# A fused FFN, attention, FFN layer on eight cores: the layer norms of the FFN in steps 0, 2, 20 and 22 of a group, the down-projection's token tiles one step apart, and half as many residual buffers

## Chip, cores and metric

One Trainium2 chip, one program on all 8 of its cores. Each core handles one of four sequences from one of its two ends. The metric is device microseconds (us) of the slowest core. TensorE, VectorE, ScalarE, GpSimd and SyncE appear as PE, DVE, ACT, POOL and SP in rows of the profile.

## What is computed

The layer is x + 0.5·FFN(norm x), then x + attention(norm x), then the FFN once more, on x of 4 x 4096 x 1024 in float32. Only the FFN is touched by the change:

```python
def bit_linear(x, w):      # values of act_quant: 8-bit integers, of weight_quant: -1, 0, 1
    xq = x + jax.lax.stop_gradient(act_quant(x) - x)
    wq = w + jax.lax.stop_gradient(weight_quant(w) - w)
    return jnp.einsum('bsd,hd->bsh', xq, wq)
h = bit_linear(x, w1)                       # 1024 -> 4096
h = depthwise_conv1d(h.transpose(0, 2, 1), conv_w, conv_b)   # 3 taps along the tokens
h = jax.nn.silu(h.transpose(0, 2, 1))
return bit_linear(h, w2)                    # 4096 -> 1024
```

## The kernel before

`ffn` runs twice: as f1 on 4096 tokens (8 groups of 512), and as f2 on 2049 tokens (4 groups). Between the two lie the projections (p2) and the attention (p3). Each engine has its own loop over steps n, with 32 steps to a group and one step for each block of 128 of the 4096 hidden channels. G is n // 32, and "step 7" in this text is n % 32 = 7. Engines meet by semaphores alone, each keeps its written order, and a program wait holds up all that stands behind it.

In step n PE makes the up-projection of block n (`up_proj`, 8 matmuls of 512 columns, L689) into one of two halves of psM, once DVE has taken block n-2 from there (wait on hd). DVE makes H(n-1) from psM (L547), the two outer taps of the convolution (L526, L555), and the running maximum (L590). ACT makes the middle tap (L860), Silu (L880) and Abs (L850). When a group is through, its scales are computed (steps 3 and 4). In steps 4 to 19 DVE multiplies two blocks a step by them (L596, 128x1024) and ACT rounds them into yq one step later (L869). That is the requantisation.

The down-projection of the group before starts at step A = 6: `mm2_chunk(g, q)`, L646, one chunk of 2 hidden blocks a step for all four token tiles k (L658, 8 matmuls), 16 chunks for output columns 0 to 511 (half 0), and 16 more for the other columns (half 1). Each half opens with a matmul of 2 rows for each tile (L654), which waits until DVE has emptied that tile of psA. Once a half is through, at step 22 or at step 6 of the next group, DVE adds the four tiles to the residual in one burst (L516, into xres[0..3]). SP stores them (`store_res`, L349) and loads the next four (`load_res`, L341), and each load waits for the store from its buffer.

The layer norm and quantisation of the coming group is spread in the same loop: `ln_at` (L306) starts tile j at step 7·j, and gives it nine stages s = 0..8, one a step. Of these s = 0 (two BATCH_NORM_STATS2, L407), 1, 3 (L419, absolute maximum), 4 (three small ones, L425 to L434) and 5 (L445) are DVE's, 2 (L751), 5 (L758, writes q16), 7 (L768) and 8 (L786) are ACT's, and 7 also has 8 transposes and one small matmul on PE. There is one input tile xin. `load_x` (L326) for the next tile stands at s = 6 and waits for q16. In f2 only the last group (tiles 13 to 16) is normalised here; the others come from DRAM.

The last tile of f1, number 32, has 127 rows, as the tiles begin one token late (`rows_of`, L294).

Of the kernel before, what the change touches and what calls it, by code (L numbers as in the profile page):

```python
# [123 lines left out]
class Build:  # L124
# [76 lines left out]
    def ffn(self, ph, NG, NTOK, xsrc, xdst, pre, startup):  # L201
# [18 lines left out]

        o_uq = take(ND * P // 2)
        o_m, o_e1, o_y = take(512), take(P), take(YR * 512)
        o_yq, o_xr, o_s2 = take(NC * 256), take(4 * 512), take(512)
# [20 lines left out]
        small = ph.sb("small", [128, 160], F32)  # L244
        sm, k0 = {}, 0
        for k, n in [("bn6", 12), ("mv", 2), ("rs", 1), ("amx", 1), ("acol", 8), ("e1c", 8),
                     ("rec", 1), ("fcol", 1), ("a2", 4), ("e2", 8), ("rec2", 4), ("s2", 4),
                     ("carry", 2 * NC), ("wacc", NC), ("wtot", 2), ("wm", 2)]:
            sm[k] = small[:, k0:k0 + n]
            k0 += n  # L250
# [13 lines left out]
        xild = ph.sem("xild")  # L264
        xfd = ph.sems("xfd", 5) if startup else []
        base = 5 if startup else pre
        xrl, xsv = ph.sems("xrl", 4), ph.sems("xsv", 4)
# [23 lines left out]
        def landed(i):  # L291
            return xfd[i] if i < len(xfd) else xild
# [28 lines left out]
        LASTN = NS + A + 34  # L321

        with nc.Block() as blk:
            @blk.sync
            def _(sync):
                def load_x(i):  # L326
                    if i > pre and not (startup and i < 5):
                        sync.wait_ge(q16d.h, q16d.at(i - pre))
# [12 lines left out]
                def load_res(g, h, k):  # L341
                    m = 8 * g + 4 * h + k
                    if m >= 4:
                        sync.wait_ge(xsv[k].h, xsv[k].at(16 * (m // 4)))
                    t = 512 * g + 128 * k
                    sync.dma_start(out=xres[k], in_=xsrc[t:t + 128, 512 * h:512 * (h + 1)]
                                   ).then_inc(xrl[k].h, xrl[k].up(16))

                def store_res(g, h):  # L349
                    for k in range(4):  # L350
                        t = 512 * g + 128 * k
                        sync.wait_ge(xod.h, xod.at(8 * g + 4 * h + k + 1))
                        sync.dma_start(out=xdst[t:t + 128, 512 * h:512 * (h + 1)],
                                       in_=xres[k]).then_inc(xsv[k].h, xsv[k].up(16))
# [15 lines left out]
                for n in range(LASTN):  # L370
                    g, ct = divmod(n, 32)
                    if n % 32 == 0 and g + 1 < NG:
                        if g + 1 < PG:
                            load_u(g + 1)
                        else:
                            load_x(4 * g + 5)
                    for i, s in ln_at(n):
# [3 lines left out]
                    if o == 10 and 0 <= tg < NG:  # L381
                        if startup and tg == 0:
                            sync.wait_ge(ternd.h, ternd.at(2 * NC))
                        for k in range(4):
                            load_res(tg, 0, k)
                    if o == A + 17 and 0 <= tg < NG:
                        store_res(tg, 0)
                        for k in range(4):
                            load_res(tg, 1, k)
                    if o == A + 1 and 0 <= tg - 1 < NG:  # L390
                        store_res(tg - 1, 1)
# [4 lines left out]
            def _(vector):  # L396
# [3 lines left out]
                def ln(i, s):  # L400
                    r = rows_of(i)
                    if s == 0:
                        vector.wait_ge(landed(i).h,
                                       landed(i).at(16 if i < base else 16 * (i - base + 1)))
                        vwait()
                        for j in range(2):
                            vector.bn_stats(sm["bn6"][:r, 6 * j:6 * j + 6],  # L407
                                            xtile(i)[:r, 512 * j:512 * (j + 1)]
                                            ).then_inc(vs.h, vs.up())
                    elif s == 1:  # L410
                        vwait()
                        if i > pre:
                            vector.wait_ge(xcd.h, xcd.at(i - pre))
                            vector.wait_ge(rsd.h, rsd.at(i - pre))
                        vector.bn_aggr(sm["mv"][:r], sm["bn6"][:r, :12]
                                       ).then_inc(bnd.h, bnd.up())
                    elif s == 3:
                        vector.wait_ge(xcd.h, xcd.at(i - pre + 1))
                        vector.reduce_max(sm["amx"][:r, 0:1], xtile(i)[:r, :], axis=AX.X,  # L419
                                          apply_absolute_value=True).then_inc(vs.h, vs.up())  # L420
                    elif s == 4:
# [3 lines left out]
                        vector.tensor_scalar(sm["acol"][:r, k:k + 1], sm["amx"][:r, 0:1],  # L425
                                             sm["rs"][:r, 0:1], 1e-5, AL.mult, AL.max
                                             ).then_inc(vs.h, vs.up())
                        vwait()
                        vector.reciprocal(sm["rec"][:r, 0:1], sm["acol"][:r, k:k + 1]
                                          ).then_inc(vs.h, vs.up())  # L430
                        vwait()
                        if i > pre:
                            vector.wait_ge(q16d.h, q16d.at(i - pre))
                        vector.tensor_scalar(sm["fcol"][:r, 0:1], sm["rec"][:r, 0:1], -127.0,  # L434
                                             sm["rs"][:r, 0:1], AL.mult, AL.mult
# [68 lines left out]
                for n in range(LASTN):  # L504
# [4 lines left out]
                    for xg, h, at in ((tg, 0, A + 16), (tg - 1, 1, A)):  # L509
                        if o == at and 0 <= xg < NG:  # L510
                            vector.wait_ge(mm2d.h, mm2d.at(32 * xg + 16 * (h + 1)))
                            for k in range(4):
                                m = 8 * xg + 4 * h + k
                                vector.wait_ge(xrl[k].h, xrl[k].at(16 * (m // 4 + 1)))
                                c = 4 * (xg % 2) + k
                                vector.scalar_tensor_tensor(  # L516
                                    xres[k], psA[:, 512 * k:512 * (k + 1)],
                                    sm["e2"][:, c:c + 1], xres[k], AL.mult, AL.add
                                ).then_inc(xod.h, xod.up())
# [84 lines left out]
            def _(tensor):  # L604
# [41 lines left out]
                def mm2_chunk(g, q):  # L646

                    h, p = divmod(q, 16)
                    for k in range(4):
                        ps = psA[:, 512 * k:512 * (k + 1)]  # L650
                        if p == 0:
# [10 lines left out]
                    ins.then_inc(mm2d.h, mm2d.up())  # L662
# [52 lines left out]
                for n in range(LASTN):  # L715
# [23 lines left out]
                    for dg, q in ((tg, o - A), (tg - 1, o + 32 - A)):  # L739
                        if 0 <= dg < NG and 0 <= q < 32:  # L740
                            if q < 16:
                                tensor.wait_ge(rqd.h, rqd.at(16 * dg + q + 1))
                            mm2_chunk(dg, q)

            @blk.scalar
            def _(scalar):
                def ln(i, s):
                    r, c = rows_of(i), column(i)
                    if s == 2:
                        scalar.wait_ge(bnd.h, bnd.at(i - pre + 1))  # L750
                        scalar.activation(xtile(i)[:r, :], xtile(i)[:r, :], AF.Identity,  # L751
                                          bias=sm["mv"][:r, 0:1], scale=-1.0
                                          ).then_inc(xcd.h, xcd.up())
                    elif s == 5:
                        scalar.wait_ge(fcd.h, fcd.at(i - pre + 1))
                        if i > pre:
                            scalar.wait_ge(ltd.h, ltd.at(i - pre))
                        scalar.activation(q16[:r, :], xtile(i)[:r, :], AF.Identity, bias=1536.0,  # L758
                                          scale=sm["fcol"][:r, 0:1]
# [76 lines left out]
                for n in range(LASTN):  # L836
# [37 lines left out]
                    if 0 <= n - 2 < NS:  # L874
                        m = n - 2
                        scalar.wait_ge(t2d.h, t2d.at(m + 1))
                        if m >= YR:
                            og, oc = divmod(m - YR, 32)
                            scalar.wait_ge(rqd.h, rqd.at(16 * og + oc // 2 + 1))
                        scalar.activation(yslot(m), cv[m % 3][:, :], AF.Silu  # L880
# [5 lines left out]
            def _(gpsimd):  # L886
                def rstd(i):
                    r = rows_of(i)
                    gpsimd.wait_ge(bnd.h, bnd.at(i - pre + 1))
                    if i > pre:  # L890
# [968 lines left out]
```

## Time and profile before

| | us |
|---|---|
| median of 3 runs | 3239.28 (3203.57 to 3274.92) |
| profiled execution | 3201.57 |
| its span, slowest core (6) | 3199.8 |
| spans of the 8 cores | 3190.7 to 3199.8 |
| f1 from its first steps to the last down-projection | 152 to 1251 |
| f2, the same | 2680 to 3197 |
| PE busy / DVE busy / ACT busy | 2818.6 / 2221.9 / 2307.9 |

Busy time counts an engine's instructions, and where matmuls follow each other their modelled durations overlap, so step lengths are read here from one start to the next.

### The profile page before, as it was taken

What the parts mean: (1) busy time and instruction counts of PE and PEld (TensorE: products, weight loads), DVE (VectorE), ACT (ScalarE), POOL (GpSimd) and SP (SyncE); (2) the same over time, 40 slices, a digit from 0 to 9 for tenths busy, and PEclk for the clock granted to TensorE, in tenths of its full rate; (3) what the DMA queues carried; (4) which work ended last, traced back from release to release, by engine and by line L of the source; (5) the groups of instructions that cost most, each with busy time, mean ns of one, the idle gap of its engine ahead of it and who ended that gap; (6) DMA issues with size and microseconds to landing.
All of it is one profiled execution on the core that took longest, in us unless ns stands there. A gap on an engine that the chain in (4) does not pass through costs nothing. (4 is left out here: it accounts for less than half of the span.)

```text
span 3199.8 us, 55797 instructions; the slowest of 8 cores (3190.7 to 3199.8 us)
## 1 busy us (share of the span) xinstructions
PE 2818.6 (88%) x14456; PEld 1331.4 (42%) x14456; DVE 2221.9 (69%) x3415; ACT 2307.9 (72%) x3131; POOL 783.2 (24%) x911
## 2 busy tenths in 40 slices
PE   0466999999997996799989999999999997899998
PEld 0143444344342442344434444444444444443443
DVE  7889999998997882232135556666665656999893
ACT  2898776766765661434579999999999994767672
POOL 1123443533533210000021111111111111454220
PEclk9989999999998998899999999999999998999999
DMA  7700112211211123633244433333333432001101
GB/s 243 213 21 27 47 40 68 53 41 40 64 50 40 27 54 96 207 102 97 66 111 132 124 100 99 92 102 97 102 93 94 105 91 77 28 34 42 59 27 66
DMA packets 135516, 261.45 MB, mean 82 GB/s; under 512 B 29096, under 2 KB 63016, under 8 KB 135210
## 3 DMA queue, kind: packets, MB, share of 16 engines
q1 hardware_dynamic: 134054, 257.66, 28.5%
q8 instruction: 130, 2.13, 0.3%
q14 instruction: 176, 1.44, 0.2%
q10 hardware_dynamic: 1156, 0.22, 0.0%
HBM read 202.65 MB, written 55.17 MB: 81 GB/s over the span
## 5 line engine op out<-in xcount | busy, mean ns | idle before, releaser
L1733 ACT ACTIVATE p3et<-p3sc 128x820 bf16<-128x820 f32 (+1 forms) x1056 | 817.8, 884 | 25.2 <-DVE p3sc L1580 16.6
L1639 PE MATMUL p3av<-p3et,p3vx 128*128 128x410 bf16 (+1 forms) x2560 | 654.9, 337 | 34.3 <-DVE p3avs L1469 33.9
L1625 PE MATMUL p3sc<-p3qd,p3kd 128*128 128x410 bf16 (+1 forms) x2560 | 651.4, 335 | 15.2 <-DMA p3qd<-qscr 10.5
L658 PE MATMUL f1psA<-T,f1big 128*128 128x512 fp8e4 x2048 | 489.4, 381 | 12.9 <-ACT f1big L869 9.8
L860 ACT ACTIVATE f1cv<-f1H,cbsb,cwsb 128x512 f32<-128x512 f32 x256 | 207.8, 812 | 240.7 <-DVE f1H L547 231.1
L1580 DVE TENSOR_TENSOR p3sc<-p3sc,p3strip 128x410 f32<-128x410 f32 (+17 forms) x432 | 201.9, 467 | 248.2 <-PE p3sc L1625 237.4
L935 POOL COPY f1small<-f1H 128x2 f32<-128x2 f32 x224 | 235.3, 1051 | 520.5 <-DVE f1H L547 418.4
L1765 POOL COPY p3vx<-V 128x2048 bf16<-128x2048 bf16 x80 | 151.6, 1896 | 792.9 <-PE p3av L1639 792.7
L1639 PEld LDWEIGHTS p3av<-p3et,p3vx 128*128 128x128 bf16 x2560 | 240.4, 97 | 250.1 <-issue 67.2
L1625 PEld LDWEIGHTS p3sc<-p3qd,p3kd 128*128 128x128 bf16 x2560 | 216.5, 97 | 280.0 <-issue 168.7
L658 PEld LDWEIGHTS f1psA<-T,f1big 128*128 128x128 f16 x2048 | 190.0, 97 | 266.6 <-issue 62.8
L689 PE MATMUL f1psM<-f1big,T 128*128 128x512 bf16 x1024 | 242.8, 379 | 14.4 <-DVE f1H L547 13.3
L658 PE MATMUL f2psA<-T,f2big 128*128 128x512 fp8e4 x1024 | 240.4, 379 | 2.5 <-ACT f2big L869 1.4
L1471 DVE RECIPROCAL p3rr<-p3avs 64x410 f32<-64x410 f32 (+1 forms) x80 | 216.8, 2710 | 8.6 <-DVE p3avs L1469 0.5
L689 PE MATMUL f1psM<-f1uqT,T 128*128 128x512 bf16 x768 | 183.5, 381 | 10.1 <-DVE f1H L547 10.1
L526 DVE SCALAR_TENSOR_TENSOR f1cv<-f1H,cwsb,f1cv 128x512 f32<-128x512 f32 x256 | 189.5, 740 | 0.9 <-ACT f1cv L860 0.5
L555 DVE SCALAR_TENSOR_TENSOR f1cv<-f1H,cwsb,f1cv 128x512 f32<-128x512 f32 x256 | 189.5, 740 | 0.1
L590 DVE TENSOR_TENSOR f1big<-f1big,f1cv 128x512 f32<-128x512 f32 x248 | 170.8, 689 | 21.5 <-ACT f1cv L850 21.1
L860 ACT ACTIVATE f2cv<-f2H,cbsb,cwsb 128x512 f32<-128x512 f32 x128 | 104.1, 814 | 111.0 <-DVE f2H L547 89.0
L1730 ACT ACTIVATE p3et<-p3sc,p3small 128x820 bf16<-128x820 f32 (+1 forms) x208 | 182.3, 973 | 0.0
L850 ACT ACTIVATE f1cv<-f1big 128x512 f32<-128x512 f32 x256 | 159.8, 624 | 12.0 <-ACT f1big L880 0.7
L880 ACT ACTIVATE f1big<-f1cv 128x512 f32<-128x512 f32 x256 | 157.1, 614 | 0.8 <-DVE f1cv L555 0.7
(200 smaller groups left out, 4176.0 us busy)
## 6 DMA issues: line engine op xcount, KB each, us to landing
p3kd<-kscr SPq DMA_DIRECT2D x160, 256.0 KB, 4.0
f1big<-w SPq DMA_DIRECT2D x64, 512.0 KB, 7.0
p3strip<-sscr SPq DMA_DIRECT2D x64, 359.0 KB, 4.5
f1big<-x SPq DMA_DIRECT2D x64, 256.0 KB, 4.7
x1s<-f1big SPq DMA_DIRECT2D x64, 256.0 KB, 4.6
p2in<-x1s SPq DMA_DIRECT2D x32, 512.0 KB, 4.6
f1xin<-x SPq DMA_DIRECT2D x27, 512.0 KB
kscr<-p2st SPq DMA_DIRECT2D x64, 128.0 KB, 2.7
```

Of the source, the lines that this page charges most:

```text
L526: vector.scalar_tensor_tensor(cv[m % 3][:, :], H[m % 2][:, 0:512], self.cw[:, 3 * c:3 * c + 1], cv[m % 3][:, :], AL.mult, AL.add).then_inc ...
L555: vector.scalar_tensor_tensor(cv[m % 3][:, :], H[m % 2][:, 2:514], self.cw[:, 3 * c + 2:3 * c + 3], cv[m % 3][:, :], AL.mult, AL.add).then ...
L658: ins = tensor.matmul(ps, yq[:, 512 * c + 128 * k:512 * c + 128 * (k + 1)], T2[:, 1024 * c + 512 * h:1024 * c + 512 * (h + 1)], start=Fals ...
L689: ins = tensor.matmul(psM[:, 512 * (n % 2):512 * (n % 2) + 512], lhs, uqT[g % 2][:, f, 2:514], start=(f == 0), stop=(f == ND - 1))
L860: scalar.activation(cv[m % 3][:, :], H[m % 2][:, 1:513], AF.Identity, bias=self.cb[:, c:c + 1], scale=self.cw[:, 3 * c + 1:3 * c + 2]).the ...
L935: gpsimd.tensor_copy(carry[:, 2 * c:2 * c + 2], H[n % 2][:, 512:514]).then_inc(coutd.h, coutd.up())
L1471: vector.reciprocal(rr[num:num + 64, 0:qw], avs[den:den + 64, 0:qw]).then_inc(rrd.h, rrd.up())
L1580: vector.tensor_tensor(x, x, strip[b % 2][:, q0 + a - rA:q0 + qw - rA], AL.add).then_inc(bandd.h, bandd.up())
L1625: ins = tensor.matmul(sc[n % 3][:, 512 * i:512 * i + qw], kd[s][:, c:c + 128], qd[s][i][:, 0:qw], start=True, stop=True)
L1639: ins = tensor.matmul(av[:, 0:qw], vx[b % 2][:, 128 * kt:128 * (kt + 1)], et[n % 4][:, QW * i:QW * i + qw], start=(t == 0 and i == 0), sto ...
L1730: scalar.activation(dst, src, AF.Exp, bias=far[:, h:h + 1]).then_inc(expd.h, expd.up())
L1733: scalar.activation(dst, src, AF.Exp).then_inc(expd.h, expd.up())
```

## The change

Stages of the layer norm are packed: tiles 0 to 3 of a group start in steps 0, 2, 20 and 22. There are two input tiles and two sets of the small columns, and `load_x` is issued two tiles ahead, still at s = 6. To make room for the second input tile, xres has two buffers in place of four. The down-projection runs token tile k in step n-k, so its four tiles end one step apart, and the additions come one a step, in steps 22 to 25 and 6 to 9. Each store is followed at once by the load for the addition two later, which reuses its buffer.

```diff
-                for j in range(4):
-                    i, s = 4 * (g + 1) + j + 1, ct - 7 * j
+                for j, at in enumerate((0, 2, 20, 22)):
+                    i, s = 4 * (g + 1) + j + 1, ct - at
...
-        xres = [big[:, o_xr + 512 * i:o_xr + 512 * (i + 1)] for i in range(4)]
+        xres = [big[:, o_xr + 512 * i:o_xr + 512 * (i + 1)] for i in range(2)]
...
-        xin = ph.sb("xin", [128, D], F32)
+        xin = [big[:, o_x:o_x + D], ph.sb("xin", [128, D], F32)[:, :]]
...
-            return xin[:, :]
+            return xin[i % 2]
...
                 def load_x(i):
-                    if i > pre and not (startup and i < 5):
-                        sync.wait_ge(q16d.h, q16d.at(i - pre))
+                    if startup and i == 6:
+                        sync.wait_ge(ternd.h, ternd.at(NC + 1))
+                    if i >= base + 2:
+                        sync.wait_ge(q16d.h, q16d.at(i - pre - 1))
...
                     for i, s in ln_at(n):
-                        if s == 6 and i >= pre and i < 4 * (g + 2):
-                            load_x(i + 1)
+                        if s == 6 and i >= pre and i + 2 < NT:
+                            load_x(i + 2)
...
+                    for xg, h, at in ((tg, 0, A + 17), (tg - 1, 1, A + 1)):
+                        if 0 <= o - at < 4 and 0 <= xg < NG:
+                            u = 8 * xg + 4 * h + o - at
+                            store_res(u)
+                            if u + 2 < 8 * NG:
+                                load_res(u + 2)
...
-                        if o == at and 0 <= xg < NG:
-                            vector.wait_ge(mm2d.h, mm2d.at(32 * xg + 16 * (h + 1)))
-                            for k in range(4):
...
+                        if 0 <= o - at < 4 and 0 <= xg < NG:
+                            k = o - at
+                            u = 8 * xg + 4 * h + k
+                            vector.wait_ge(mm2d.h, mm2d.at(32 * xg + 16 * (h + 1) + k))
+                            vector.wait_ge(xrl[u % 2].h, xrl[u % 2].at(16 * (u // 2 + 1)))
...
-                def mm2_chunk(g, q):
-
-                    h, p = divmod(q, 16)
+                def mm2_step(n):
+
+                    ins = None
                     for k in range(4):
                         ps = psA[:, 512 * k:512 * (k + 1)]
+                        at = n - 32 - A - k
+                        if not 0 <= at < NS:
+                            continue
+                        g, q = divmod(at, 32)
+                        h, p = divmod(q, 16)
+                        if k == 0 and q < 16:
+                            tensor.wait_ge(rqd.h, rqd.at(16 * g + q + 1))
...
-                            scalar.wait_ge(mm2d.h, mm2d.at(32 * (tg - 1) + 17 + p))
+                            scalar.wait_ge(mm2d.h, mm2d.at(32 * (tg - 1) + 20 + p))
```

SP's queue in f1 at the end of group 5 and in group 6, before. x1s is the residual's target, x0 its source; a row of 128x1024 or 127x1024 is an input tile of the layer norm, one of 128x512 a residual tile, and xsv, xod and q16d say that a store has landed, an addition is done, and q16 is written:

```order
L330 DMA f1xin<-x0 128x1024 [waits f1q16d]
L330 DMA f1xin<-x0 127x1024 [waits f1q16d]
L353 DMA x1s<-f1big 128x512 [waits f1xod] x4
L346 DMA f1big<-x0 128x512 [waits f1xsv0]
L346 DMA f1big<-x0 128x512 [waits f1xsv1]
L346 DMA f1big<-x0 128x512 [waits f1xsv2]
L346 DMA f1big<-x0 128x512 [waits f1xsv3]
```

The same queue after the change, from step 28 of group 5 to step 9 of group 6:

```order
L338 DMA f1big<-x0 128x1024 [waits f1q16d]
L338 DMA f1xin<-x0 128x1024 [waits f1q16d]
L361 DMA x1s<-f1big 128x512 [waits f1xod]
L354 DMA f1big<-x0 128x512 [waits f1xsv0]
L338 DMA f1big<-x0 127x1024 [waits f1q16d]
L361 DMA x1s<-f1big 128x512 [waits f1xod]
L354 DMA f1big<-x0 128x512 [waits f1xsv1]
L361 DMA x1s<-f1big 128x512 [waits f1xod]
```

The load of 127 rows moved from step 20 to step 8, and stands there ahead of a store and of a load that waits for that store. In the other groups with layer norms a load of 128 rows has its place.

DVE's queue before, from the end of step 5 through step 6 of a group of f1 (f1psA is the down-projection, f1big the residual tile and the stored blocks):

```order
L596 TENSOR_TENSOR f1big<-f1big 128x1024 [waits f1s2cd]
L445 TENSOR_SCALAR f1small<-f1small,m1fold 128x1 [waits f1vs,f1e1bd]
L516 SCALAR_TENSOR_TENSOR f1big<-f1psA,f1small,f1big 128x512 [waits f1mm2d,f1xrl0]
L516 SCALAR_TENSOR_TENSOR f1big<-f1psA,f1small,f1big 128x512 [waits f1xrl1]
L516 SCALAR_TENSOR_TENSOR f1big<-f1psA,f1small,f1big 128x512 [waits f1xrl2]
L516 SCALAR_TENSOR_TENSOR f1big<-f1psA,f1small,f1big 128x512 [waits f1xrl3]
L526 SCALAR_TENSOR_TENSOR f1cv1<-f1H0,cwsb,f1cv1 128x512 [waits f1t1d,f1cind]
L547 TENSOR_TENSOR f1H1<-f1psM,f1e1bc0 128x512 [waits f1mm1d,f1t1d,f1t2d,f1coutd]
L555 SCALAR_TENSOR_TENSOR f1cv1<-f1H0,cwsb,f1cv1 128x512 [waits f1t0d]
```

DVE's queue after, from the end of step 6 (small operations of tile 1) to the start of step 8:

```order
L435 TENSOR_SCALAR f1small<-f1small 128x1 [waits f1rsd,f1vs]
L439 RECIPROCAL f1small<-f1small 128x1 [waits f1vs]
L444 TENSOR_SCALAR f1small<-f1small 128x1 [waits f1vs,f1q16d]
L526 SCALAR_TENSOR_TENSOR f1big<-f1psA,f1small,f1big 128x512 [waits f1mm2d,f1xrl1]
L536 SCALAR_TENSOR_TENSOR f1cv2<-f1H1,cwsb,f1cv2 128x512 [waits f1t1d,f1cind]
L557 TENSOR_TENSOR f1H0<-f1psM,f1e1bc0 128x512 [waits f1mm1d,f1t1d,f1t2d,f1coutd]
L565 SCALAR_TENSOR_TENSOR f1cv2<-f1H1,cwsb,f1cv2 128x512 [waits f1t0d]
L600 TENSOR_TENSOR f1big<-f1big,f1cv1 128x512 [waits f1yad,f1mxd]
L606 TENSOR_TENSOR f1big<-f1big 128x1024 [waits f1s2cd]
L455 TENSOR_SCALAR f1small<-f1small,m1fold 128x1 [waits f1vs,f1e1bd]
L526 SCALAR_TENSOR_TENSOR f1big<-f1psA,f1small,f1big 128x512 [waits f1mm2d,f1xrl0]
```

The burst of four additions became one addition at the head of each of four steps, and every one now waits for a residual load (xrl) into one of two buffers.

## Rows read from the trace of the kernel before

**Rows 1.** Stretches: us; busy PE, PEld, DVE, ACT, POOL; PE clock; DMA share, GB/s

```profile
540.46:667.77 127.31, 121.10 (x574) 52.83 (x572) 118.93 (x190) 89.14 (x129) 56.32 (x72) 1.00 0.19 51
921.82:1070.06 148.24, 125.23 (x574) 53.20 (x573) 117.85 (x188) 88.25 (x129) 53.44 (x67) 0.92 0.15 40
```

**Rows 2.** The same view: steps 7 to 22 of group 3 of f1

```profile
553.51:621.62 68.11, 61.92 (x291) 25.75 (x290) 66.41 (x101) 51.69 (x73) 37.05 (x37) 1.00 0.20 61
```

**Rows 3.** Timeline, PE in steps 5 to 7: start, duration, engine, line, operation

```profile
544.82 1.90 PE L689 MATMUL f1psM<-f1big,T 128*128 128x512 bf16 x8
...
548.28 1.90 PE L689 MATMUL f1psM<-f1big,T 128*128 128x512 bf16 x8
...
553.51 1.90 PE L689 MATMUL f1psM<-f1big,T 128*128 128x512 bf16 x8
...
555.25 0.61 PE L611 MATMUL f1psT<-ident16sb,f1q 128*128 128x128 f16 x8
...
555.97 1.89 PE L658 MATMUL f1psA<-T,f1big 128*128 128x512 fp8e4 x8
```

**Rows 4.** Timeline, DVE in steps 7 to 12 of the same group

```profile
559.26 1.27 DVE L407 BATCH_NORM_STATS2 f1small<-f1xin 128x6 f32<-128x512 f32 x2
...
567.84 0.74 DVE L526 SCALAR_TENSOR_TENSOR f1cv<-f1H,cwsb,f1cv 128x512 f32<-128x512 f32 x1
...
570.36 1.21 DVE L596 TENSOR_TENSOR f1big<-f1big 128x1024 f32<-128x1024 f32 x1
...
571.50 1.21 DVE L419 TENSOR_REDUCE f1small<-f1xin 128x1 f32<-128x1024 f32 x1
...
576.28 0.20 DVE L425 TENSOR_SCALAR f1small<-f1small 128x1 f32<-128x1 f32 x1
...
577.10 0.75 DVE L526 SCALAR_TENSOR_TENSOR f1cv<-f1H,cwsb,f1cv 128x512 f32<-128x512 f32 x1
```

**Rows 5.** Timeline of the same group: additions, and SP's input load, stores and residual loads

```profile
549.31 2.72 DVE L516 SCALAR_TENSOR_TENSOR f1big<-f1psA,f1small,f1big 128x512 f32<-128x512 f32 x4
...
550.47 0.33 SPq L330 DMA_DIRECT2D f1xin<-x  x1
...
550.89 2.35 SPq L353 DMA_DIRECT2D x1s<-f1big  x4
...
555.32 3.86 SPq L346 DMA_DIRECT2D f1big<-x  x4
```

**Rows 6.** Timeline, SP's queue at step 22 of group 1, with no input load

```profile
490.82 2.29 SPq L353 DMA_DIRECT2D x1s<-f1big  x4
493.21 3.50 SPq L346 DMA_DIRECT2D f1big<-x  x4
```

**Rows 7.** Issue to landing of the residual loads (L346), then stores (L353)

```profile
DMA to landing us min/median/max: 2.6/4.5/6.7
DMA to landing us min/median/max: 2.0/4.2/8.1
```

**Rows 8.** Timeline of group 6: the load of 127 rows, and who waits

```profile
991.16 1.13 ACT L758 ACTIVATE f1q<-f1xin,f1small 128x1024 f16<-128x1024 f32 x1
...
992.38 0.24 SPq L330 DMA_DIRECT2D f1xin<-x  x1
...
1014.58 1.29 DVE L407 BATCH_NORM_STATS2 f1small<-f1xin 127x6 f32<-127x512 f32 x2 [17.96 <-DMA f1xin<-x]
...
1016.66 0.58 PE L654 MATMUL f1psA<-cs,negsb 2*128 2x512 f16 x1 [17.89 <-DVE f1big L516]
...
1022.50 3.30 PE L689 MATMUL f1psM<-f1uqT,T 128*128 128x512 bf16 x8
```

**Rows 9.** Stretches as in rows 1: within the 127-row load, and within one of 128 rows

```profile
1000.00:1004.00 4.00, 0.00 (x0) 0.00 (x0) 0.00 (x0) 0.00 (x0) 0.00 (x0) 0.68 0.06 26
...
965.00:966.60 1.60, 1.60 (x15) 1.10 (x14) 1.60 (x3) 1.51 (x3) 1.60 (x2) 1.00 0.76 305
```

**Rows 10.** Timeline of f1's end: PE between its two last halves

```profile
1219.03 0.37 PE L654 MATMUL f1psA<-cs,negsb 2*128 2x512 f16 x1 [1.07 <-DVE f1big L516]
```

More of the change, by code:

```diff
@@ L291, in landed, with lnt @@
         def landed(i):
-            return xfd[i] if i < len(xfd) else xild
+            return xfd[i] if i < len(xfd) else xild[i % 2]
+        def lnt(name, i):
+            w = {"bn6": 12, "mv": 2}.get(name, 1)
+            return sm[name][:, w * (i % 2):w * (i % 2) + w]
         def rows_of(i):
@@ L374, in _ @@
                             load_u(g + 1)
-                        else:
+                        elif g + 1 == max(PG, 1):
                             load_x(4 * g + 5)
+                            load_x(4 * g + 6)
                     for i, s in ln_at(n):
-                        if s == 6 and i >= pre and i < 4 * (g + 2):
-                            load_x(i + 1)
+                        if s == 6 and i >= pre and i + 2 < NT:
+                            load_x(i + 2)
                     tg, o = tail(n)
-                    if o == 10 and 0 <= tg < NG:
-                        if startup and tg == 0:
+                    if o == 10 and tg == 0:
+                        if startup:
                             sync.wait_ge(ternd.h, ternd.at(2 * NC))
[L384 to L391, printed above, removed]
+                        load_res(0)
+                        load_res(1)
+                    for xg, h, at in ((tg, 0, A + 17), (tg - 1, 1, A + 1)):
[4 more added lines that the diff above has]
+                                load_res(u + 2)
                 for s in xsv:
@@ L403, in ln @@
                         vector.wait_ge(landed(i).h,
[L404 removed]
+                                       landed(i).at(16 if i < base else
+                                                    16 * ((i - base) // 2 + 1)))
                         vwait()
                         for j in range(2):
[L407 removed]
+                            vector.bn_stats(lnt("bn6", i)[:r, 6 * j:6 * j + 6],
                                             xtile(i)[:r, 512 * j:512 * (j + 1)]
@@ L509, in _ @@
                     for xg, h, at in ((tg, 0, A + 16), (tg - 1, 1, A)):
-                        if o == at and 0 <= xg < NG:
-                            vector.wait_ge(mm2d.h, mm2d.at(32 * xg + 16 * (h + 1)))
[L512 to L519, printed above, removed]
+                        if 0 <= o - at < 4 and 0 <= xg < NG:
[3 more added lines that the diff above has]
+                            vector.wait_ge(xrl[u % 2].h, xrl[u % 2].at(16 * (u // 2 + 1)))
+                            c = 4 * (xg % 2) + k
+                            vector.scalar_tensor_tensor(
+                                xres[u % 2], psA[:, 512 * k:512 * (k + 1)],
+                                sm["e2"][:, c:c + 1], xres[u % 2], AL.mult, AL.add
+                            ).then_inc(xod.h, xod.up())
                     if 0 <= n - 2 < NS:
@@ L661, in mm2_chunk @@
                                 start=False, stop=(c == NC - 1))
-                    ins.then_inc(mm2d.h, mm2d.up())
+                    if ins is not None:
+                        ins.then_inc(mm2d.h, mm2d.up())
                 def up_proj(n):
@@ L738, in _ @@
                             e1_broadcast(i)
[L739 to L743, printed above, removed]
+                    mm2_step(n)
             @blk.scalar
@@ L879, in _ @@
                             scalar.wait_ge(rqd.h, rqd.at(16 * og + oc // 2 + 1))
+                        if startup and m < 32:
+                            k = (o_y + 512 * m + 511) // 1024
+                            scalar.wait_ge(ternd.h, ternd.at(NC + k + 1))
                         scalar.activation(yslot(m), cv[m % 3][:, :], AF.Silu
```

74 lines of the change are left out of this document (38 added, 36 removed).

## The prediction

> **What bounds the kernel now.** I read the spans of the cores first (within 0.3% of each other), then the two FFNs group by group in the view of busy time by stretch, cut at step 4 of each group, then PE's and DVE's timeline in one group, then SP's queue.
>
> A typical group with layer norms, from step 4 of group 3 to step 4 of group 4, takes 127.31 us, and DVE is busy for 118.93 of it, ACT for 89.14 [rows 1]. PE's step from one up-projection to the next is 548.28 - 544.82 = 3.46 us where nothing holds it. The step with the four opening matmuls takes 5.23, so 1.77 more, and a tile's transposes and small matmul add 555.97 - 555.25 = 0.72 [rows 3]. DVE's step in the requantisation is 571.50 - 567.84 = 3.66, of which L596 is 1.14. Without that one it is 2.52 [rows 4]. So in steps 4 to 19 DVE is slower than PE even before any layer norm, and in the rest of the group it has 0.94 a step to spare.
>
> Steps 7 to 22 show what that makes. They take 68.11 us with DVE busy for 66.41 [rows 2]. PE alone would need 16 x 3.46 + 3 x 0.72 + 1.77 = 59.3. So PE loses 8.8 us there, and DVE is the bound. PE's loss is less than DVE's surplus, since psM has two halves: DVE may be late by some 2.8 us (an estimate: DVE's work from step 3 to 19 is 74.7, PE's 63.3, and 11.4 - 8.6 is left over) before PE waits.
>
> Group 5 to 6 takes 148.24, 20.9 more than group 3 to 4, at a mean clock of 0.92 [rows 1]. One DVE instruction waits 17.96 us for its input tile: the load of 127 rows, issued at 992.38 and used at 1014.58, 22.2 us later. PE stands still for 17.89 behind it. The clock falls to its lower level, 1.2 GHz (0.50), within the gap, as the mean of 0.68 over 1000 to 1004 shows, and at 1022.50 eight matmuls still take 3.30 us in place of 1.90. That is the other 3 us [rows 8, 9].
>
> **The change part by part.**
>
> *Layer norms packed.* In steps 4 to 19, DVE's norm work was: of tile 0 the small ones and L445 (0.82 + 0.2), of tiles 1 and 2 everything, 1.27 + 0.2 + 1.2 + 0.82 + 0.2 = 3.7 each, in all 8.4 [rows 4]. After: tile 0 the same 1.0, tile 1 its maximum, small ones and L445, 2.2, in all 3.2. So 5.2 us leave the stretch where DVE is the bound. They go to steps 20 to 27, where DVE has 0.94 a step. Tiles 2 and 3 now overlap there with four additions of 0.68. Step by step DVE's surplus over PE is +0.3, -0.7, +0.5, +0.6, +0.1, +0.6 (steps 20 to 25), and DVE arrives there already as late as it may be, so about 1.6 come back; steps 2 and 3 give back 0.3. Net gain 3.3 us for each group with norms: f1's groups 1 to 6 and one of f2, 7 x 3.3 = 23. If the lateness left is larger than I think the gain is 5.2. If the bunches of ACT work (its L768 and L758 both stand in step 7) cost PE as well, it is 2. Group 0 has its norms too, but is held by ACT's work on the weights, which the change leaves: 0, give or take 2.
>
> *Two input tiles.* The load of 127 rows is issued 14 steps, some 50 us, ahead of its use. Its 18 us wait on DVE and the 3 us of low clock go: 21 us.
>
> *Residual buffers and the order of SP.* Here is the price. An addition at step 9 (tile 3, call it u7) needs a load which waits for the store of u5 to land; u5 is added at step 7. SP's queue has `load_x`, which waits for q16 of norm tile 1, ahead of that store. Take DVE's start of step 6 as 0. Its steps 6, 7 and 8 take 5.2, 4.5 and 4.3 (3.66, an addition of 0.66, small norm work), so u7 is due at 14.0. q16 is written by ACT at the end of its step 7, behind L860, L869, L880 and L768, at 11.5. SP issues the input load at 11.6 and the store at 12.0. How long does that store take? Behind an input load issued 0.42 earlier the first store let the next load go 555.32 - 550.89 = 4.4 later, and with no input load 493.21 - 490.82 = 2.4 [rows 5, 6], so a store does queue behind an input load's 512 KB. I take 4.2, as it is one store, not four. The residual load takes 2.6 to 6.7, and I take 2.8, since it is alone in the queue [rows 7]. So u7's data is there at 19.0 and DVE waits 5.0 us, in a stretch where every us of DVE is a us of the kernel. Bounds: 2.4 + 2.6 gives 3.0; 4.4 + 4.5 gives 6.9. Tile 2 (u6) has its store at 0.8, its data by 8.5, and is due at 9.7: no wait. In steps 22 to 25 no input load stands near, data after 0.8 + 2.4 + 2.9 = 6.1, due after 7.8: none.
>
> PE stands idle for those 5 us. Within the 18 us gap the clock had already fallen by 1004 [rows 9]; I add 1.5 for a short time at the lower level (bounds 0 and 3, the loss after the long gap). Half 1 exists in groups 2 to 6 of f1 and in group 2 of f2.
>
> *Group 6.* There the input load at step 8 is the one of 127 rows. While it is under way DMA engines are busy for 0.06, one in sixteen, at 26 GB/s; a load of 128 rows has 0.76 [rows 9]. One engine carries it all for 20 us. The store of u5 is issued 0.4 behind it on the same queue. If its share on that engine waits, it lands at 11.6 + 22.2 + 0.5 = 34.3, u7's data is there at 37.1, and DVE waits 37.1 - 14.0 = 23 us, plus 3 of low clock: the old stall once more, in a new place. If it passes, the wait is the 5 of every group. The nearest rows are the 4.4 against 2.4 above, by which stores do not pass loads, so I take 23.
>
> The Trainium skill ("DMA: Bandwidth & Descriptors", section "Queues, rings and completion order") says that each DMA engine consumes the descriptors of one ring in ring order, and (section "Why a DMA increments its semaphore by 16 and not by 1") that a tile of 127 partitions goes to one engine and one of 128 to sixteen. The trace agrees with the second by its 0.06, and no row has a store behind the 127-row load. By the rule the group-6 wait is 23, without it 5.
>
> *Ends of the FFNs.* With no up-projection left, PE waits 1.07 between halves [rows 10]. Spread over four steps that becomes about 2.3: the additions wait for the end of a PE step each, and the fourth for its load. At the very end u6 and u7 need loads behind stores that were only possible after u4 and u5: with T the end of PE, u4 is stored at T-1.8, u6 loaded by T+3.3, u5's store goes at T+1.0, u7 is loaded by T+6.0, added by T+6.8 and landed at T+9.1. Before, the last of four additions ended at T+2.8, and its store landed near T+6. So 1.2 + 3 = 4.2 for each FFN, 8.4 in all (bounds 4 and 12).
>
> *At nothing.* The down-projection has the same matmuls with the same wait for yq at the head of a step. ACT's wait for mm2d moves by 3 steps, but yq is read 12 steps earlier than it is rewritten. The new waits on ternd in group 0 are for ACT's own earlier work.
>
> **Sum**, against the profiled 3201.6: group 1 -3.3; groups 2 to 5 and one of f2, 5 x (-3.3 + 5.0 + 1.5) = +16.0; group 6 -3.3 - 21 + 23 + 3 = +1.7; ends +8.4. Together +22.8, so 3224 for an execution like the profiled one. The median of the runs shown is 37.7 above that execution and their lowest 2.0. The same spread would put a median anywhere from 3224 to 3262; I name 3235.
>
> **Rivals.**
>
> *The slow load is out of the way.* If a store's share does not queue behind other loads, group 6 costs 5 and not 23, and no long gap follows: 22.8 - 18 - 3 = +1.8, and with the store at 2.4 the other waits shrink by 1.8 each (6 x 1.8 = 11): -9, 3193. For it: nothing else ran beside the 127-row load, so no row shows a block. Against: 4.4 against 2.4 [rows 5, 6].
>
> *The change does all it is for.* All 8.8 us of PE's loss go in seven groups, 62, and 21 in group 6, less 8 at the ends: -75, 3127. Against it: DVE keeps 3.66 a step against 3.46, and a fourth addition whose load begins after step 8. That needs landings under 2 us, below the shortest of rows 7.
>
> *Every half stalls (the slower side).* If a store and a load in turn take the medians of rows 7, 4.2 + 4.5, the chain for u2 or u6 is 9.5 against 7.8 due, and u3's, which starts after it, is later by another 1.5. Some 3.2 for each of 22 halves is +70 on top of the waits at step 9, less what these hide: about +80, 3282. It decides from a chain of store and load over 7 us. For it: medians. Against: these medians are of four transfers issued together.
>
> **How the numbers follow.** Forecast 0.62, the slow load out of the way 0.20, all that it is for 0.05, every half 0.10, something else 0.03. Two per cent is 64 us, about what a measurement of this kernel can tell from no change. The first two and the milder forms of the others fall within it: 0.87. Faster by more 0.05, slower by more 0.08. The range goes from 3190 (the first rival on a fast run) to 3285 (every half, or a median at the top of the spread).
>
> **What would show it.** Right: DVE waits for a residual load once in each of groups 2 to 5, near 5 us, and for 20 to 25 us in group 6; no wait for the input tile; the requantisation stretch without that wait shorter by 3 to 5 us. Wrong: a 127-row load with stores landing in its midst, waits in steps 22 to 25, or PE's loss unchanged where no transfer is waited for.

## The result, and the profile after

The changed kernel took 3238 us (3237.49, 3237.60 and 3238.06) against 3203.6 for the kernel before on the same chip, ratio 1.0107, 95% interval 1.0077 to 1.0136. It is slower by 34 us: clear of the interval, and well inside two per cent. Every ratio leaves out disturbed executions, of which the 3239.28 shown as the median of before is one, and the times in the table of the experiments also leave out those 13 to 35 us longer than the rest of their kernel; the traces of a1 and a2 are of such, with 1534 and 1533 us for the projections and the attention in place of 1511. The profiled execution's span is 3236.5, 36.7 more than before.

The view of busy time by stretch, of the kernel after, cut at step 4 of a group as in [rows 1] (groups 2, 3, 6 and 7 of f1, then its end up to the first load of the projections):

```profile
412.66:542.03 129.37, 122.24 (x573) 54.06 (x572) 118.81 (x190) 89.21 (x129) 57.26 (x72) 0.97 0.16 50
542.03:671.45 129.42, 122.28 (x574) 54.26 (x573) 118.82 (x190) 89.21 (x129) 57.49 (x72) 0.97 0.17 50
931.10:1077.66 146.56, 122.23 (x573) 54.09 (x572) 116.61 (x186) 88.56 (x129) 53.68 (x67) 0.92 0.11 37
1077.66:1188.95 111.29, 110.60 (x502) 46.76 (x500) 100.96 (x148) 74.26 (x107) 27.93 (x28) 1.00 0.12 39
1188.95:1281.77 92.82, 67.77 (x300) 29.05 (x300) 27.25 (x28) 17.50 (x17) 0.00 (x0) 0.91 0.20 63
```

The same end of f1 before:

```profile
1181.33:1261.40 80.07, 64.92 (x288) 27.81 (x288) 26.43 (x28) 17.50 (x17) 0.00 (x0) 0.91 0.24 66
```

A group with norms went from 127.3 to 129.4 though DVE's work is the same to 0.1 us: a new wait costs more than the packing gives. Group 6 (148.2 before) is at 146.6 and still has its low mean clock of 0.92. The end, 80.1 us before, is 92.8.

Who DVE waited for, in the view of waits of the kernel after (us in total, times, longest): group 3, then group 6.

```profile
DVE f1big L526 <- DMA f1big<-x: 5.6, 1, 5.6
...
DVE f1big L526 <- DMA f1big<-x: 23.1, 1, 23.1
```

No input tile is waited for any more. The chain to the wait of group 3, from the timelines of DVE and SP (SPq rows are issues of DMAs):

```profile
561.59 0.74 DVE L526 SCALAR_TENSOR_TENSOR f1big<-f1psA,f1small,f1big 128x512 f32<-128x512 f32 x1
...
563.65 0.33 SPq L338 DMA_DIRECT2D f1big<-x  x1
564.07 0.38 SPq L361 DMA_DIRECT2D x1s<-f1big  x1
568.81 0.33 SPq L354 DMA_DIRECT2D f1big<-x  x1
...
571.70 0.75 DVE L526 SCALAR_TENSOR_TENSOR f1big<-f1psA,f1small,f1big 128x512 f32<-128x512 f32 x1 [5.60 <-DMA f1big<-x]
```

The second tile's addition is through at 562.3, but SP has its input load to issue first, so the store goes 1.7 us late, and it lets the next load go 4.7 us later, where a store in steps 22 to 24 takes 2.0.

In group 6, in place of the wait of 17.96 us in [rows 8] DVE waits 23.12 us for a residual tile. The timeline of the kernel after shows how:

```profile
950.66 0.74 DVE L526 SCALAR_TENSOR_TENSOR f1big<-f1psA,f1small,f1big 128x512 f32<-128x512 f32 x1
951.51 1.14 ACT L772 ACTIVATE f1q<-f1big,f1small 128x1024 f16<-128x1024 f32 x1
952.72 0.25 SPq L338 DMA_DIRECT2D f1big<-x  x1
953.05 7.84 SPq L361 DMA_DIRECT2D x1s<-f1big  x1
975.55 0.33 SPq L354 DMA_DIRECT2D f1big<-x  x1
978.29 0.75 DVE L526 SCALAR_TENSOR_TENSOR f1big<-f1psA,f1small,f1big 128x512 f32<-128x512 f32 x1 [23.12 <-DMA f1big<-x]
979.18 0.58 PE L671 MATMUL f1psA<-cs,negsb 2*128 2x512 f16 x1 [21.69 <-DVE f1big L526]
```

The addition of the second tile is through at 951.4. SP first waits for q16 (the ACT row, done at 952.65), then issues the 127-row load, and only then the store. That store's landing is in the view of DMA issues of this stretch:

```profile
x1s<-f1big SPq DMA_DIRECT2D x1, 256.0 KB, 22.4
```

22.4 us, where such a store takes 2.0 to 6.0 in groups 2 to 5 of the same trace. The next residual load follows at 975.55, and the addition that needs it at 978.29. PE stands still for 21.69 us behind it.

Where the 36.7 us came from, start of step 4 to start of step 4, from the timelines of both:

| stretch | before | after | difference | forecast |
|---|---|---|---|---|
| f1 up to group 1 | 288.9 | 289.7 | +0.8 | 0 |
| group 1 | 124.5 | 123.0 | -1.5 | -3.3 |
| groups 2 to 5 | 127.1, 127.3, 127.7, 126.4 | 129.4, 129.4, 128.9, 130.8 | +10.0 | +12.8 |
| group 6 | 148.2 | 146.6 | -1.6 | +1.7 |
| group 7 | 111.3 | 111.3 | 0 | 0 |
| end of f1 | 80.1 | 92.8 | +12.7 | +4.2 |
| projections, attention, f2's group 0 | 1511.4 | 1512.3 | +0.9 | 0 |
| f2's other groups | 115.2, 126.3, 111.3 | 115.4, 128.9, 111.3 | +2.8 | +3.2 |
| end of f2 | 74.3 | 86.8 | +12.5 | +4.2 |

The rows are of the slowest core of each execution, 6 before and 5 after. Core 5 of the kernel before took 127.1, 126.4, 126.6 and 126.4 in groups 2 to 5, so on the same core these grow by 12.0 and not by 10.0.

### The profile page after: what moved, and what is told of

It is laid out like the page before. It is cut to its first block and busy times, and to the rows that moved or that the text cites. A ratio compares the mean times of both kernels' runs of the same rounds, so it can differ in the third digit from the quotient of the medians.

```text
span 3236.5 us, 55885 instructions; the slowest of 8 cores (3226.2 to 3236.5 us)
## 1 busy us (share of the span) xinstructions
PE 2820.9 (87%) x14456; PEld 1338.6 (41%) x14456; DVE 2222.1 (69%) x3415; ACT 2308.4 (71%) x3131; POOL 785.8 (24%) x911
## 5 line engine op out<-in xcount | busy, mean ns | idle before, releaser
L952 POOL COPY f1small<-f1H 128x2 f32<-128x2 f32 x224 | 250.9, 1120 | 527.5 <-DVE f1H L557 426.1
L864 ACT ACTIVATE f1cv<-f1big 128x512 f32<-128x512 f32 x256 | 160.0, 625 | 12.5
L952 POOL COPY f2small<-f2H 128x2 f32<-128x2 f32 x96 | 114.6, 1193 | 194.1 <-DVE f2H L557 120.9
```

Source lines behind the costliest of these rows:

```text
L952: gpsimd.tensor_copy(carry[:, 2 * c:2 * c + 2], H[n % 2][:, 512:514]).then_inc(coutd.h, coutd.up())
```

## Experiments

Every run is compared with the kernel before on the same chip. The projections and the attention, which no kernel here changes, vary from one execution to the next, so the stretches of the FFNs are given beside the times. The first column of numbers says how many of the executions behind the ratio lie in the range of times; b1 and c1 rest on two each.

| run | times (us), executions | ratio (95%) | groups 2 to 5 | group 6 | end of f1, f2 |
|---|---|---|---|---|---|
| before | 3200 to 3207, 35 of 45 | 1 | 126.4 to 127.7 | 148.2 | 80.1, 74.3 |
| after | 3237 to 3238, 3 of 3 | 1.0107 (1.0077 to 1.0136) | 128.9 to 130.8 | 146.6 | 92.8, 86.8 |
| a1, tile split | 3216 to 3219, 6 of 7 | 1.0023 (0.9985 to 1.0061) | 128.8 to 130.9 | 129.4 | 91.5, 84.6 |
| a2, store first | 3181 to 3184, 3 of 7 | 0.9955 (0.9910 to 1.0000) | 123.4 to 123.7 | 123.4 | 91.5, 88.3 |
| a3, norms at 7·j | 3201 to 3204, 6 of 7 | 0.9998 (0.9973 to 1.0023) | 126.4 to 127.1 | 126.4 | 91.4, 86.5 |
| a4, buffers at the end | 3214 to 3218, 8 of 9 | 1.0014 (0.9981 to 1.0046) | 128.9 to 129.6 | 146.6 | 81.5, 77.9 |
| b1, before, tile split | 3180 to 3184, 2 of 2 | 0.9937 (0.9913 to 0.9961) | 126.4 to 127.8 | 127.0 | 80.9, 79.2 |
| b2, before, staggered | 3203 to 3205, 6 of 7 | 1.0017 (0.9999 to 1.0035) | 126.4 | 147.6 | 81.0, 77.2 |
| c1, all mends | 3165, 2 of 2 | 0.9885 (0.9861 to 0.9908) | 123.4 to 123.7 | 123.4 | 81.9, 78.0 |
| c2, c1 with norms at 7·j | 3182 to 3185, 6 of 7 | 0.9945 (0.9930 to 0.9959) | 126.4 to 127.2 | 126.4 | 81.5, 78.0 |
| d1, load on ACT's queue | 3210 to 3214, 7 of 7 | 1.0008 (0.9969 to 1.0046) | 128.6 to 130.7 | 123.9 | 92.9, 86.6 |

The ratios include the executions that the ranges of times leave out, four of seven for a2. The end of f2 alone differs by up to 5 us between kernels with the same code there (before and b1), so its numbers are good to that.

**a1: the 127-row tile in two loads, in the changed kernel.**

```diff
+                    for lo, hi in ((0, 112), (112, 127)) if r == 127 else ((0, r),):
+                        sync.dma_start(out=xtile(i)[lo:hi, :], ...
...
+                                                    16 * ((i - base) // 2 + 1 + (r == 127))))
```

The last line is in DVE's wait, which has one more landing to count.

> The changed kernel with the one 127-row input tile loaded by two DMAs, of 112 and 15 rows. Theory (the 23.1 us wait of DVE's addition in group 6 of f1 is the store behind the 127-row load): that wait shrinks to the 5.6 to 7 us of the other groups, group 6 goes from 146.6 us to about 129.5, the kernel loses 17 us, 3237.6 to about 3220, ratio to before 1.005. Rival (the long wait is made by the order of stores and residual loads alone, the row count does not matter): group 6 stays at 146 and the time at 3237.

Measured: group 6 fell from 146.6 to 129.4, the time to 3218. In the view of waits of this kernel, group 6:

```profile
DVE f1big L528 <- DMA f1big<-x: 6.0, 1, 6.0
```

The long wait was the queue behind the 127-row load, as the theory had it. What is left is the wait of every group.

**a2: SP's stores and residual loads ahead of its input load.**

```diff
-                    for i, s in ln_at(n):
-                        if s == 6 and i >= pre and i + 2 < NT:
-                            load_x(i + 2)
                     tg, o = tail(n)
...
                             if u + 2 < 8 * NG:
                                 load_res(u + 2)
+                    for i, s in ln_at(n):
+                        if s == 6 and i >= pre and i + 2 < NT:
+                            load_x(i + 2)
```

> The changed kernel with SP's residual stores and loads of a step ahead of its input load; nothing else. Theory (the store of the second tile queues behind load_x, first on SP for q16, then on the DMA queue): the waits of DVE for a residual load at step 9, 5.6 to 7 us in groups 2 to 5 and in f2 and 23.1 in group 6, go to under 1; each group falls by about 5.5 and group 6 by 23 to 26; together 50 us, about 3187, ratio 0.995. Rival 1 (with two buffers a chain of store and load is simply longer than two steps, whatever the order): the waits stay at 3 or more in each group, and only group 6 gains, about 3220. Rival 2 (those waits hide behind PE's lateness): waits go, time falls by less than 10 beyond group 6.

Measured: no DVE wait for a residual load is left in group 3. Groups 2 to 5 take 123.4 to 123.7, group 6 too, and the time is 3181 to 3184 in the three executions of the table, 53 to 58 below the changed kernel. The theory stands for the groups, and rival 1 (two buffers are too few in themselves) and rival 2 (the waits hide behind PE's lateness) fall there. The 127-row load is as slow as ever, with a store behind it. SP's timeline of this kernel:

```profile
929.21 0.25 SPq L338 DMA_DIRECT2D f1big<-x  x1
929.55 7.59 SPq L361 DMA_DIRECT2D x1s<-f1big  x1
952.11 0.33 SPq L354 DMA_DIRECT2D f1big<-x  x1
```

Now it is the third tile's store that waits, and the load behind it is not needed before step 22. The same 22 us are hidden by having moved one place in the queue.

**a3: norms in steps 0, 7, 14 and 21 in the changed kernel.**

```diff
-                for j, at in enumerate((0, 2, 20, 22)):
+                for j, at in enumerate((0, 7, 14, 21)):
```

> The changed kernel with the layer norms started in steps 0, 7, 14 and 21 as before, with the two input tiles, the two residual buffers and the staggered tiles kept. Theory: no input load stands ahead of the store of the second tile (they are at steps 6, 13, 20, 27), so no wait at step 9, and the 127-row load is issued 8 steps ahead of its use, over 22 us, so no wait there; but the 3.3 us a group that packing gave are lost. Groups 2 to 5 about 127, group 6 about 127 to 128, ends as in the changed kernel: 3237.6 - 5 x 2.3 - 19 + 1.5 = about 3209, ratio 1.002. Rival (packing gave nothing): 3195 or less. Rival (packing gave the full 8.8): 3237 or more.

Measured: 3201 to 3204, groups 126.4 to 127.1. It fell a little further than forecast (3209). The forecast took groups at 127 and they came at 126.4, and the end of f1 was 91.4. So the changed order of the norms brings a wait that costs more than the packing gives. With the old order DVE never waits at step 9. Of the additions in steps 22 to 25, one waits 1.9 us in group 1 and one 2.0 us in group 5, and the stall at the slow load is gone as well.

**a4: six residual buffers in the last group and at the end.** The two input tiles, free by then, serve as four more.

```diff
+        U0 = 8 * (NG - 2)
+        xall = xres + [t[:, 512 * j:512 * (j + 1)] for t in xin for j in range(2)]
+        def slot_of(u):
+            return u % 2 if u < U0 else (u - U0) % 6
...
+                    if n == 32 * (NG - 1):
+                        sync.wait_ge(q16d.h, q16d.at(NT - pre))
+                        for u in range(U0 + 2, U0 + 6):
+                            load_res(u)
```

> The changed kernel with six residual buffers from the last group's step 22 on, the two input tiles being free by then, so that the additions at the end of an FFN have their data loaded ahead. Theory (the 12.8 and 12.5 us that the ends got longer are the chain store, load, addition with two buffers while PE's steps are 1.73 us): ends of 80.1 and 74.3 us come back to within 3 us of before; total 3237.6 - 22 = about 3215, ratio 1.004. Rival (it is the staggering itself: four waits of PE for an addition in place of one): the waits for DMA in the ends go, but the ends stay 8 or more longer than before, 3230.

Measured: ends 81.5 and 77.9, time 3214 to 3218. The theory stands, and the staggering as such accounts for 1 to 4 us of each end. In the changed kernel PE and DVE between the two last halves of f1 look like this:

```profile
1229.82 0.37 PE L671 MATMUL f1psA<-cs,negsb 2*128 2x512 f16 x1 [1.07 <-DVE f1big L526]
...
1233.10 0.37 PE L671 MATMUL f1psA<-cs,negsb 2*128 2x512 f16 x1 [0.64 <-DVE f1big L526]
...
1235.67 0.75 DVE L526 SCALAR_TENSOR_TENSOR f1big<-f1psA,f1small,f1big 128x512 f32<-128x512 f32 x1 [2.72 <-DMA f1big<-x]
...
1236.57 0.37 PE L671 MATMUL f1psA<-cs,negsb 2*128 2x512 f16 x1 [0.84 <-DVE f1big L526]
...
1239.27 0.75 DVE L526 SCALAR_TENSOR_TENSOR f1big<-f1psA,f1small,f1big 128x512 f32<-128x512 f32 x1 [2.84 <-DMA f1big<-x]
...
1240.16 0.37 PE L671 MATMUL f1psA<-cs,negsb 2*128 2x512 f16 x1 [0.96 <-DVE f1big L526]
...
1268.58 0.75 DVE L526 SCALAR_TENSOR_TENSOR f1big<-f1psA,f1small,f1big 128x512 f32<-128x512 f32 x1 [4.57 <-DMA f1big<-x]
...
1272.06 0.75 DVE L526 SCALAR_TENSOR_TENSOR f1big<-f1psA,f1small,f1big 128x512 f32<-128x512 f32 x1 [2.72 <-DMA f1big<-x]
```

Where before PE waited once for 1.07 us [rows 10], it waits four times, and the third and fourth additions wait for data. With six buffers the same place reads:

```profile
1228.60 0.37 PE L691 MATMUL f1psA<-cs,negsb 2*128 2x512 f16 x1 [0.64 <-DVE f1big L546]
...
1231.44 0.37 PE L691 MATMUL f1psA<-cs,negsb 2*128 2x512 f16 x1 [0.21 <-DVE f1xin L546]
...
1234.01 0.39 PE L691 MATMUL f1psA<-cs,negsb 2*128 2x512 f16 x1
...
1257.12 2.27 DVE L546 SCALAR_TENSOR_TENSOR f1big<-f1psA,f1small,f1big 128x512 f32<-128x512 f32 x3 [0.55 <-PE f1psA L695]
```

**b1: the kernel before with only the tile split** (the edit of a1, with the same change in DVE's wait).

> The kernel before with its one 127-row input tile loaded as 112 and 15 rows. Theory (the 18 us stall of group 6 is the load on one DMA engine): group 6 goes from 148.2 to 127 us, 3202 to 3181, ratio 0.9935. Rival (a tile that is loaded one step ahead is late anyway, and the split only shortens the wait to some 5 us): 3186. Rival 2 (not the load): 3202.

Measured: group 6 at 127.0, 3180 and 3184, ratio 0.9937. Two input tiles were not needed to be rid of the stall: the split of one load does it. Of the split load DVE waits 0.6 us.

**b2: the kernel before with only the staggered tiles and spread additions**, and its four residual buffers, each store followed by the load four later.

```diff
-                    for dg, q in ((tg, o - A), (tg - 1, o + 32 - A)):
-                        if 0 <= dg < NG and 0 <= q < 32:
...
+                    mm2_step(n)
...
+                            u = 8 * xg + 4 * h + o - at
+                            store_res(u)
+                            if u + 4 < 8 * NG:
+                                load_res(u + 4)
```

> The kernel before with the staggered token tiles and spread additions alone: four residual buffers, one input tile, layer norms in steps 0, 7, 14, 21. Theory (staggering by itself is worth little): groups with norms 126.5 in place of 127.3, the 18 us stall of group 6 stays, the ends grow by 1 to 4 us each since PE waits for four additions one at a time; 3202, ratio 1.000. Rival (staggering costs: each addition must wait for the end of PE's step): groups 128 or more, 3210. Rival 2 (it is what gains): 3190 or less.

Measured: groups 126.4 each, 0.7 less than before on average (on most of the other cores of before groups 3 to 5 take 126.3 to 126.7 too), the stall stays (147.6), 3203 to 3205. Staggering by itself is worth nothing that can be told from zero.

**c1 and c2: all mends together, and the same with the old order of the norms.** Edits as in a1, a2 and a4 (c1), and those with a3's (c2).

> The changed kernel with all three mends: residual stores and loads ahead of the input load on SP, six residual buffers at the end, the 127-row tile split. Theory (the three costs add up): 3182 of the first alone less 20 of the ends, about 3161, ratio 0.987; the split adds nothing, since the slow load is no longer in anyone's way. Rival (the mends overlap): 3175 or more.

> The kernel with all three mends, but layer norms in steps 0, 7, 14 and 21. It measures the packing of the norms by itself, with no wait for a transfer in either kernel. Theory (packing is worth 3.1 us in each of seven groups): 3161 + 21 = 3182, ratio 0.9935. Rival (packing is worth nothing once the transfers are out of the way): 3161.

Measured: 3165 and 3182 to 3185. The costs add up but for 4 us (3161 was expected), and c1 beats the kernel before by 1.15% and the changed one by 2.2%. The difference of the two is the packing of the norms by itself, but for residual waits of 2.1 us at most: 2.7 to 3.5 us in the groups 2 to 6 (126.4 against 123.4 in groups 4 and 6), 2.8 in f2's (126.2 against 123.4) and 2.0 in group 1. Group 3 of c1, then of c2:

```profile
536.60:660.30 123.70, 120.55 (x574) 53.09 (x574) 118.73 (x190) 89.22 (x129) 59.46 (x72) 1.00 0.17 52
...
542.92:669.60 126.68, 121.34 (x574) 52.73 (x572) 119.01 (x190) 89.31 (x129) 51.03 (x72) 1.00 0.16 51
```

DVE is busy for 118.7 of 123.7, so moving its work about within the group could give back 5.0 us at most. c2 takes as long as b1, 3182 to 3185 against 3180 to 3184: beside the split of one load, all of the change but the packing is worth nothing that these runs show.

**d1: the 127-row load on ACT's queue, whole, and as early as in the changed kernel.**

```diff
+                        if startup and i + 2 == NT - 1:
+                            k = NT - 1
+                            scalar.wait_ge(q16d.h, q16d.at(i - pre + 1))
+                            scalar.dma_start(
+                                out=xtile(k)[:127, :], in_=xsrc[token0(k):token0(k) + 127, :]
+                            ).then_inc(landed(k).h, landed(k).up(16))
```

> The changed kernel with the 127-row tile still loaded whole and at the same time (behind q16 of tile 1 in group 6), but issued by ACT on its own DMA queue, so that SP's store of the second tile no longer stands behind it in one queue. Theory (what holds the store is its place in the queue): DVE's wait in group 6 falls from 23.1 to 3 to 8 us, group 6 to 128 to 131, 3237.6 to about 3220, ratio 1.005. Rival (the one DMA engine is busy for 20 us, whatever the queue): the wait stays at 20 or more and the time at 3237.

Measured: no residual wait at all in group 6, which takes 123.9, and 3210 to 3214. That is below what the theory gave, for the edit took two things from SP: the queue and the wait for q16. The timeline of this kernel:

```profile
950.94 0.33 SPq L361 DMA_DIRECT2D x1s<-f1big  x1
952.20 0.26 ACTq L779 DMA_DIRECT2D f1big<-x  x1
953.08 0.33 SPq L354 DMA_DIRECT2D f1big<-x  x1
955.92 0.33 SPq L361 DMA_DIRECT2D x1s<-f1big  x1
962.83 0.33 SPq L354 DMA_DIRECT2D f1big<-x  x1
```

The store of the second tile left 2.1 us earlier and was out of the way. The store at 955.92 is the test proper: issued 3.7 us into the slow load, it let the next load, which waits for its landing, go 6.9 us later, not 20. The rival (the engine is full, whatever the queue) falls. The place in one queue is what held the store for 22 us. With the slow load in another queue a store takes 6.9 us, some 5 more than the 2.0 of an undisturbed one.

## Why the prediction was right or wrong

**The number named.** The sum of the working was +22.8 us on the profiled execution, slower. I then added an allowance of 11 us for the spread of the runs and named 3235, which stands below the 3239.28 shown for before, and so says a little faster, against the sign of its own sum. That step failed. The spread stood in full in the 3239.28 and only in part in my 3235. The comparison had 3203.57 and 3203.61 before and 3237.49 to 3238.06 after, a ratio of 1.0107 (1.0077 to 1.0136), slower. So the sentence by which two per cent is about what can be told from no change was wrong as well. Against the 3203.6 of the comparison the sum gives 3203.6 + 22.8 = 3226, measured 3238. That 3238 lies near 3235 is luck: the allowance of 11 is as large as the 12 that the sum lacks, most of it at the ends of the FFNs.

**The bound.** Right. DVE bounds steps 4 to 19; with nothing else in the way a group fell when its norm work left these steps (c1 against c2).

**Layer norms packed.** Forecast 3.3 us a group, measured 2.7 to 3.5 (2.0 in group 1). Right in mechanism and size. From the up-projection of step 4 to that of step 20, group 4 takes 61.9 us in c1 and 66.2 in c2, and from there to the next step 4 it takes 61.5 and 60.2. So 4.3 us leave the stretch and 1.3 come back, where I had 5.2 and 1.9.

**Two input tiles.** The wait for the 127-row tile went, as forecast. That the load was the cause b1 shows, by mending it alone.

**Residual wait at step 9.** Forecast 5.0 us (bounds 3.0 and 6.9), measured 5.6, 5.6, 5.5 and 7.0 in groups 2 to 5, in that place; a2 shows that SP's order makes it. The store behind the input load took 4.7 us in group 3, where I had 4.2, and 6.0 in group 5. The 1.5 us that I added for a low clock failed: group 3 takes 129.4 with its wait of 5.6 and 123.7 without (a2), a difference of 5.7. The mean clock of 0.97 shows that PE was at 1.2 GHz for a while, but DVE is the bound there, and PE at half speed for a few us loses nothing that DVE does not lose too.

**Group 6.** Forecast 23 us of wait, measured 23.1. The 3 us of clock on top failed for the same reason: 146.6 against 123.4 in a2 is 23.2, all of it wait. By that the group came out 1.6 faster than before, where I had 1.7 slower. The rule of the Trainium skill that was weighed here ("DMA: Bandwidth & Descriptors", "Queues, rings and completion order": descriptors of one ring are consumed in ring order) agrees with the trace, the store having landed after 22.4 us behind the 127-row load. The same section says that an engine goes round between the rings it has work for; d1 agrees, with a store that was through after 6.9 us during the slow load. The rival by which the load is out of the way is wrong for this kernel.

**Ends of the FFNs.** The term that was mis-sized: forecast 4.2 each, measured 12.7 and 12.5. Three parts of it, in f1: (1) the half that ends in the last group but one, with no up-projection beside it, costs 3.2 (DVE waits 3.19 and 1.83 us there for residual loads) and was left out altogether; (2) between the two last halves 5.2, where I had 1.2: PE waits for four additions, 3.5 us in all in place of 1.07, and has 12 matmuls more to do, 2.6 us, since its later tiles run up to three steps behind; (3) after PE's end 4.4, where I had 3. In the last part u5's store left 0.95 us after PE's end, as forecast, but it stood 0.42 us behind u6's load on the queue and took 3.9 us to land, where I had 2.2, and u6's load took 3.7 us until its addition, where I had 2.8. Of the 12.7, a4 gives back 11.3 by loading ahead, so the chain of store and load through two buffers is the cause of most of it, and a steady state with PE's step of 3.46 us does not show it, as the end has steps of 1.73.

**Every half stalls, all that it is for.** Neither came. In steps 22 to 25 of the groups no residual load is waited for; only the ends, with their shorter steps, have such waits.

## What to carry to other kernels

When a buffer ring is halved to make room for another, write down the chain store, landing, load, landing for its shortest due time, and do so for the end of the loop too, where the steps are shorter. Read the issuing queue as one line: a load that is moved ahead of its use by many steps stands there ahead of something else, and its wait and its transfer time are then that other's. Here the slow transfer was best mended itself (the split of one load for 21 us), and not hidden.

## What the hardware showed that I had not expected

A DMA issue can itself take long. Behind the 127-row load the issue of the next store took 7.84 us on SP (7.59 in a2), where every other such store and load of f1 in that trace took 0.33 to 0.42, but for one input load of 1.03 at the start. SP has no other row within these 7.84 us. With the slow load in the other queue (d1) the issue of the stores took 0.33.

Half a clock for PE cost nothing where DVE is the bound: 5.6 us of wait cost 5.7 us, and 23.1 cost 23.2, though the mean clock of these groups was 0.97 and 0.92. In the kernel before it did cost, as that stall ends at step 22, where PE is the later one. Rows of before, and then of b1, for the same place in group 6:

```profile
1025.64 1.89 PE L658 MATMUL f1psA<-T,f1big 128*128 128x512 fp8e4 x8
...
1026.11 0.69 DVE L547 TENSOR_TENSOR f1H<-f1psM,f1e1bc 128x512 f32<-128x512 f32 x1 [1.83 <-PE f1psM L689]
```

```profile
1000.13 0.37 PE L656 MATMUL f1psA<-cs,negsb 2*128 2x512 f16 x1 [0.55 <-DVE f1big L518]
...
1005.17 1.89 PE L660 MATMUL f1psA<-T,f1big 128*128 128x512 fp8e4 x8
```

From the first opening matmul to the down-projection behind the next up-projection PE took 1025.64 - 1016.66 = 8.98 us before [rows 8] and 1005.17 - 1000.13 = 5.04 in b1, 3.9 less. With PE's wait of 17.89 in place of 0.55 that makes 21.3, and group 6 took 148.2 against 127.0, which is 21.2. DVE, which had no wait right after the stall in the changed kernel, waits 1.83 us for PE here.

Why the projections and the attention take some 22 us longer in some executions stays open.
